# Cross-attention and feed-forward on eight cores: probabilities turned by DVE in 32x32 blocks and moved inside SBUF

## The chip, the cores and the metric

The kernel runs on one Trainium2 chip, on all 8 of its cores, each with its own part of the tokens; the cores exchange nothing. The time is the device time of the slowest core in microseconds (us). The engines of a core are PE (TensorE, matmuls and transposes), DVE (VectorE), ACT (ScalarE), POOL (GpSimd) and SP (SyncE, which here only issues transfers). Each runs its own list of steps strictly in order; they are tied together by semaphores.

## The reference

Everything is float32. x is 4 x 2048 x 512, the context 4 x 128 x 512; there are 16 heads of 32 columns.

```python
q, k, v = ln(x) @ w_q.T + b_q, ctx @ w_k.T + b_k, ctx @ w_v.T + b_v      # ln: layer norm without weights
attn = softmax(q_h @ k_h.T * 32 ** -0.5)                                  # per head h, over 128 keys
x = x + (attn @ v_h, heads side by side) @ out_w.T + out_b
h = ln(x) @ weight @ aux_weight1 @ aux_weight2
x = x + tanh(h + bias)
```

## The kernel before

Each core takes half a batch: 1024 tokens as four tiles t = 0..3 of 256 tokens, and a tile is two sub-tiles of 128 tokens. Matmuls whose precision matters are done in three passes over a high and a low part of each operand ("hi" is a rounding copy, "lo" the difference), so a product of 128 x 512 by 512 x 512 is 12 matmuls. Scores and contexts use the heads' 32 rows or columns as four parts of the array.

The steps have names, and each engine has a written list of them (ORDER); LOADS is the order in which SP issues the loads. A name is step.tile.number.

- PE: XT turns the normalised x, Q makes queries (four a tile), S the scores of half the heads (half 0 or 1), T turns the probabilities of one unit (below), X makes the contexts of a half, O the output projection of a sub-tile, Z turns the second layer norm's result, F is the feed-forward product. K, KT, V are for keys and values. WH and W fold the three feed-forward weights into one (W.0 is the first product, W.1 the second). HOLD keeps PE at work until the first data are there.
- A unit n is one of 8 parts of a tile's scores: a half and one of four heads' groups, 4 slots of 128 tokens x 128 keys, in all 128 partitions (tokens) x 512.
- DVE: max (maxima of a unit), rec (reciprocals of the sums), xstat/xnorm and ystat/ynorm (layer norms), xlo, qlo, clo, zlo, flo, lo (low parts), res (residual and its statistics), arg (F plus bias), copy, res2, vals (values plus bias).
- ACT: exp (four exps of a unit, each with its row sums), xhi, qhi, chi, zhi, fhi, hi (high parts), tanh, copy.
- POOL: norm (probabilities of a unit times the reciprocals, in place), xrstd/yrstd, bias, some lo, xnorm, ynorm and res2.
- SP: loads, then the nine stores.

The way of a unit is S, max, exp, rec, norm, T, copy, X. T (`transpose_probs`) does four PE transposes of 128 x 128 into one PSUM bank; copy (`copy_probs_t`, 18 on DVE, 14 on ACT) brings the bank to `probs_t` in SBUF, where keys are the partitions, and X (`context`) streams it against the values. There is one buffer `probs` and one `probs_t` for each half, so exp of a tile waits until the tile before has been read, and a copy until X of the tile before is done. S needs all exps of the half before, as there is one set of score banks. PE's other results go round four banks in PE's order (`dense_banks`).

The set of loads is 10.8 MB, mostly 256 KB each (x by 512 KB); SP issues them at the start without waiting.

Of the kernel before, what the change touches and what calls it, by code (L numbers as in the profile page):

```python
# [60 lines left out]
w0.0 w1.0 w0.1 w1.1 x0 w0.2 bq w1.2 w1.3 w2.3 w0.3 w2.0 wk.1 ctx wk.0 w2.1 wk.2 wk.3 w2.2 wo.1 wq.2 bk wo.2 wq.0  # L61
wv.1 x1 wq.1 wq.3 wv.2 wo.0 bf x2 bv wv.3 wv.0 wo.3 bo x3
# [3 lines left out]
        HOLD.0.0 HOLD.0.1 WH.0.0 W.0.0 WH.0.1 HOLD.0.2 W.0.1 WH.0.2 W.0.2 WH.0.3 W.0.3 XT.0.0 XT.0.1 K.0.0 K.0.1  # L66
        K.0.2 K.0.3 W.1.0 W.1.1 W.1.2 KT.0.0 W.1.3 Q.0.0 Q.0.1 Q.0.2 Q.0.3 XT.1.0 XT.1.1 S.0.0 Q.1.0 Q.1.1 Q.1.2
        Q.1.3 XT.2.0 XT.2.1 S.0.1 T.0.0 V.0.0 Q.2.0 Q.2.1 T.0.1 T.0.2 S.1.0 T.0.3 T.0.4 T.0.5 T.0.6 T.0.7 Q.2.2
        Q.2.3 X.0.0 X.0.1 S.1.1 T.1.0 T.1.1 O.0.0 O.0.1 T.1.2 T.1.3 T.1.4 Z.0.0 S.2.0 XT.3.0 XT.3.1 F.0.0 T.1.5
        T.1.6 T.1.7 Q.3.0 Q.3.1 Q.3.2 X.1.0 X.1.1 S.2.1 T.2.0 T.2.1 O.1.0 O.1.1 T.2.2 Z.0.1 S.3.0 Z.1.0 T.2.3 Q.3.3  # L70
# [6 lines left out]
        hi.wv.3 qhi.0.0 fhi.1.3 qhi.0.1 qhi.0.2 hi.wo.3 qhi.0.3 xhi.1.0 xhi.1.1 hi.wv.0 exp.0.0 exp.0.1 qhi.1.0
        exp.0.2 qhi.1.1 exp.0.3 qhi.1.2 qhi.1.3 xhi.2.0 xhi.2.1 exp.0.4 exp.0.5 exp.0.6 exp.0.7 qhi.2.0 qhi.2.1
        copy.0.2 copy.0.1 hi.wo.1 copy.0.3 exp.1.0 exp.1.1 exp.1.2 exp.1.3 qhi.2.2 qhi.2.3 chi.0.0 chi.0.1 exp.1.4
        exp.1.5 exp.1.6 exp.1.7 copy.1.2 zhi.0.0 copy.1.3 xhi.3.0 xhi.3.1 exp.2.0 exp.2.1 copy.1.5 copy.1.6 copy.1.7  # L80
        tanh.0.0 qhi.3.0 exp.2.2 exp.2.3 qhi.3.1 qhi.3.2 chi.1.0 chi.1.1 exp.2.4 exp.2.5 exp.2.6 exp.2.7 copy.2.2
# [5 lines left out]
        hi.w1.0 hi.w0.1 hi.w1.1 lo.w1.1 xstat.0.0 lo.w0.2 lo.w1.2 xnorm.0.1 xnorm.0.0 lo.w1.3 lo.w2.3 hi.w2.0
        lo.w0.3 lo.w2.0 lo.wk.1 lo.ctx.0 lo.wk.0 hi.wk.2 lo.w2.1 lo.wk.2 flo.0.0 flo.0.1 lo.w2.2 flo.0.2 flo.0.3
        xlo.0.0 xlo.0.1 flo.1.0 hi.wq.2 kbias.0.0 xstat.1.0 lo.wq.1 flo.1.1 lo.wq.3 hi.wv.1 lo.wq.2 xnorm.1.0
        lo.wq.0 xnorm.1.1 hi.wo.0 klo.0.0 xstat.2.0 flo.1.2 hi.wv.2 flo.1.3 qlo.0.0 qlo.0.1 qlo.0.2 qlo.0.3 xlo.1.0  # L90
        xlo.1.1 max.0.0 max.0.1 max.0.2 xnorm.2.0 max.0.3 lo.wv.1 lo.wv.3 xnorm.2.1 qlo.1.0 qlo.1.1 rec.0.0 rec.0.1
        xstat.3.0 qlo.1.2 qlo.1.3 rec.0.2 rec.0.3 max.0.4 max.0.5 max.0.6 xlo.2.0 xlo.2.1 copy.0.0 max.0.7 rec.0.4
        vals.0.0 rec.0.5 rec.0.6 xnorm.3.1 qlo.2.0 qlo.2.1 rec.0.7 max.1.0 max.1.1 copy.0.4 copy.0.5 rec.1.0 max.1.2
        max.1.3 copy.0.6 copy.0.7 rec.1.1 rec.1.2 rec.1.3 qlo.2.2 qlo.2.3 clo.0.0 clo.0.1 copy.1.0 max.1.4 max.1.5
        max.1.6 max.1.7 rec.1.4 res.0.0 ystat.0.0 copy.1.1 ynorm.0.0 res.0.1 ystat.0.1 copy.1.4 zlo.0.0 rec.1.5
        rec.1.6 rec.1.7 max.2.0 max.2.1 xlo.3.0 rec.2.0 xlo.3.1 arg.0.0 max.2.2 max.2.3 rec.2.1 qlo.3.0 qlo.3.1
        rec.2.2 rec.2.3 clo.1.0 clo.1.1 qlo.3.2 max.2.4 copy.2.0 max.2.5 max.2.6 max.2.7 rec.2.4 rec.2.5 res.1.0
        ystat.1.0 copy.2.1 res.1.1 ystat.1.1 rec.2.6 rec.2.7 max.3.0 max.3.1 zlo.0.1 zlo.1.0 rec.3.0 copy.2.3
        max.3.2 max.3.3 qlo.3.3 copy.2.4 rec.3.1 rec.3.2 arg.0.1 arg.1.0 rec.3.3 copy.2.5 copy.2.7 ynorm.1.1 clo.2.0
        copy.3.1 max.3.4 max.3.5 clo.2.1 zlo.1.1 rec.3.4 max.3.6 max.3.7 rec.3.5 res.2.0 ystat.2.0 res.2.1 ystat.2.1  # L100
        rec.3.6 rec.3.7 res2.1.0 arg.1.1 copy.3.3 copy.3.5 copy.3.6 ynorm.2.0 clo.3.0 clo.3.1 zlo.2.0 res.3.0
        ystat.3.0 res.3.1 ystat.3.1 ynorm.3.0 ynorm.3.1 arg.2.0 zlo.2.1 arg.2.1 zlo.3.0 zlo.3.1 res2.2.1 arg.3.0
        arg.3.1 arg.3.2 res2.3.1 res2.3.2
""",
    "gpsimd": """
        lo.w1.0 lo.w0.0 lo.w0.1 xrstd.0.0 lo.wk.3 xrstd.1.0 xrstd.2.0 lo.wv.2 lo.wv.0 norm.0.0 norm.0.1 norm.0.2
        lo.wo.2 xrstd.3.0 lo.wo.3 norm.0.3 norm.0.4 norm.0.5 norm.0.6 norm.0.7 lo.wo.0 lo.wo.1 bias.0.0 norm.1.0
        norm.1.1 norm.1.2 norm.1.3 bias.0.1 bias.1.0 xnorm.3.0 norm.1.4 yrstd.0.0 yrstd.0.1 bias.1.1 norm.1.5
        norm.1.6 norm.1.7 norm.2.0 ynorm.0.1 norm.2.1 norm.2.2 norm.2.3 bias.2.0 res2.0.0 yrstd.1.0 ynorm.1.0
# [677 lines left out]
```

## Time and profile before

| what | us |
|---|---|
| median of 3 runs (lowest to highest) | 153.79 (153.72 to 154.01) |
| the profiled execution | 155.16 |
| its span, first to last instruction of the slowest core | 153.4 |
| spans of the 8 cores | 150.6 to 153.4 |
| busy: PE / DVE / ACT / POOL | 144.4 / 112.5 / 93.5 / 79.7 |
| loads' stretch | about the first 39 us |
| PE's transposes of probabilities, busy | 16.3 |
| exps, first to last | 45.3 to 122.8 |

The profiled execution's own time is a little above its span, as the program's start and end lie around it; a profiled run is also a little longer than a plain one. Busy times of pipelined instructions overlap: the pace of an operation is read from how far apart starts stand when several follow in a row, and is shorter than the duration of one.

### The profile page before, as it was taken

Reading aid. Unit: us, or ns where it says so; the run is one execution under the profiler, and the core shown is the slowest. Engines: PE = TensorE matmul, PEld = TensorE weight load, DVE = VectorE, ACT = ScalarE, POOL = GpSimd, SP = SyncE. Lnnn points to the kernel's source line nnn. Section 1 sums busy time; section 2 is a strip of 40 time slices with the busy share of each in tenths; the row PEclk is TensorE's granted clock in tenths of the full one; section 3 lists DMA queues with packets and bytes.
Section 4 is the critical chain, followed back from the end, with each engine's and each line's share of the span. In section 5 each row is a group of like instructions: output and inputs, shape, how many; then the busy total and the mean of one; then the engine's idle time right before and its main releaser. Section 6 shows DMA issues by size and latency. Waiting matters only on the chain.

```text
span 153.4 us, 3516 instructions; the slowest of 8 cores (150.6 to 153.4 us)
## 1 busy us (share of the span) xinstructions
PE 144.4 (94%) x1254; PEld 123.3 (80%) x1254; DVE 112.5 (73%) x239; ACT 93.5 (61%) x349; POOL 79.7 (52%) x78
## 2 busy tenths in 40 slices
PE   7979969999999899999999999999999999999980
PEld 7858846889999789978888979898878885888870
DVE  0299869699889896869987629889449977575641
ACT  4025375174569979994987995959647927105130
POOL 1462002020530599999939929199870557934130
PEclk9999999999999999999999999999999999999999
DMA  5999999999000000000000000100010010100113
GB/s 140 214 303 289 308 334 308 350 265 279 19 6 0 4 0 0 4 0 4 2 0 0 4 0 6 71 0 6 0 68 4 0 67 2 73 0 0 68 68 137
DMA packets 6784, 13.06 MB, mean 85 GB/s; under 512 B 880, under 2 KB 1136, under 8 KB 6768
## 3 DMA queue, kind: packets, MB, share of 16 engines
q1 hardware_dynamic: 6768, 12.85, 27.4%
q8 instruction: 10, 0.16, 0.4%
q14 instruction: 6, 0.05, 0.1%
HBM read 10.75 MB, written 2.10 MB: 84 GB/s over the span
## 4 chain that ended last, share of the span: by engine, by line
PE 57%; POOL 15%; DMA 9%; SPq 5%; ACT 5%; DVE 4%; issue 3%; DVEq 0%; POOLq 0%
PE ps L584 38%; DMA w_raw<-in_w 7%; POOL probs L395 6%; PE ps L692 6%; PE ps L682 5%; SPq L363 4%; PE ps L606 4%; PE ps L703 4%; POOL wo_lo L275 3%; ACT probs L421 3%; POOL x_sb L318 2%; DMA out_y<-work 2%; POOL xn L282 1%; POOL wk_lo L275 1%; DVE st L534 1%
## 5 line engine op out<-in xcount | busy, mean ns | idle before, releaser
L421 ACT ACTIVATE probs<-ps,neg_max 128x128 f32<-128x128 f32 x128 | 45.0, 404 | 6.1 <-DVE neg_max L491 6.1
L395 POOL TENSOR_TENSOR probs<-probs,rden 128x512 f32<-128x512 f32 x32 | 33.2, 1060 | 18.6 <-DVE rden L496 18.6
L421 ACT ACTIVATION_READ_ACCUMULATOR probs<-ps,neg_max 128x1 f32 x128 | 31.3, 245 | 0.0
L491 DVE TENSOR_REDUCE neg_max<-ps 128x4 f32<-128x512 f32 x32 | 20.3, 678 | 0.9 <-PE ps L682 0.9
L584 PE MATMUL ps<-xn_t,wq_hi 128*128 128x256 f32 x128 | 19.0, 282 | 0.0
L584 PE MATMUL ps<-wo_hi,ctx_o 128*128 128x512 f32 x64 | 16.9, 396 | 0.2 <-ACT ctx_o L429 0.2
L584 PEld LDWEIGHTS ps<-xn_t,wq_hi 128*128 128x128 f32 x128 | 16.7, 188 | 0.2
L692 PE MATMUL ps<-ident,probs 128*128 128x128 f32 x128 | 16.3, 274 | 0.1
L692 PEld LDWEIGHTS ps<-ident,probs 128*128 128x128 f32 x128 | 14.3, 141 | 1.2 <-DVE q L511 0.2
L584 PEld LDWEIGHTS ps<-wo_hi,ctx_o 128*128 128x128 f32 x64 | 11.7, 188 | 2.7 <-issue 0.4
L682 PEld LDWEIGHTS ps<-keys,q 32*128 32x128 f32 x384 | 11.4, 186 | 2.4 <-issue 2.4
L682 PE MATMUL ps<-keys,q 32*128 32x128 f32 x384 | 12.5, 274 | 0.3 <-ACT probs L421 0.3
L511 DVE SCALAR_TENSOR_TENSOR q<-ps,b_q,q 128x256 fp32r<-128x256 f32 x16 | 7.3, 478 | 7.2 <-ACT q L442 7.2
L386 POOL TENSOR_TENSOR rstd<-ve,minus_half 128x2 f32<-128x2 f32 x4 | 3.7, 936 | 16.1 <-DVE ve L539 16.1
L341 DVE COPY probs_t<-ps 128x512 f32<-128x512 f32 x18 | 11.9, 680 | 0.0
L341 ACT COPY probs_t<-ps 128x512 f32<-128x512 f32 x14 | 8.3, 633 | 5.9 <-PE ps L692 5.9
L525 DVE TENSOR_TENSOR work<-ps,b_f 128x512 f32<-128x512 f32 (+1 forms) x9 | 5.6, 629 | 7.3 <-issue 3.6
L270 ACT CAST w_hi<-w_raw 128x512 fp32r<-128x512 f32 x8 | 5.0, 623 | 9.8 <-DMA w_raw<-in_w_t 7.6
L330 POOL TENSOR_TENSOR work<-work,x_sb 128x512 f32<-128x512 f32 x5 | 6.5, 1298 | 8.4 <-ACT work L453 8.4
L448 ACT CAST zn_t_hi<-ps 128x512 fp32r<-128x512 f32 x6 | 3.5, 588 | 11.3 <-PE ps L606 11.3
L318 POOL TENSOR_TENSOR x_sb<-x_sb,b_o 128x512 f32<-128x512 f32 x8 | 10.2, 1292 | 0.0
L584 PE MATMUL ps<-xn_t,wq_lo 128*128 128x256 f32 x64 | 10.1, 279 | 0.0
(107 smaller groups left out, 306.5 us busy)
## 6 DMA issues: line engine op xcount, KB each, us to landing
w_raw<-in_w SPq DMA_DIRECT2D x8, 256.0 KB, 7.9
x_sb<-in_x SPq DMA_DIRECT2D x4, 512.0 KB, 13.0
out_y<-work SPq DMA_DIRECT2D x7, 256.0 KB, 2.5
w_raw<-in_w_t SPq DMA_DIRECT2D x4, 256.0 KB, 6.3
wk_raw<-in_wk_t SPq DMA_DIRECT2D x4, 256.0 KB, 11.0
wo_raw<-in_wo_t SPq DMA_DIRECT2D x4, 256.0 KB, 11.8
...
```

Of the source, the lines that this page charges most:

```text
L275: eng.tensor_tensor(lo[w][:, part], raw[w][:, part], hi[w][:, part].bitcast(F32), ALU.subtract).then_inc(whole_lo[w] if w in WHOLE else w_ ...
L318: eng.tensor_tensor(x_sb[t][:, s], x_sb[t][:, s], b_o[:], ALU.add).then_inc(biased, 1)
L330: eng.tensor_tensor(work[:, s, cols], work[:, s, cols], x_sb[t][:, s, cols], ALU.add).then_inc(out_done[n], 1)
L341: copy(probs_t[half][:, :, h], bank("T", t, n).rearrange("p (c t) -> p c t", c=CH)).then_inc(copied[n], 1)
L363: sp.dma_start(raw[w][:, int(k)], weight_in[w][int(k)]).then_inc(in_w[w][int(k)], 16)
L395: nc.gpsimd.tensor_tensor(probs[:, n], probs[:, n], rden[:, n].unsqueeze(2).to_broadcast([P, SLOTS, KEYS]), ALU.mult).then_inc(norm_done, 1)
L421: last = nc.scalar.activation(probs[:, n, i], by_slot(ps[:, SCORE_BANKS[n % HG]])[:, i], ACT.Exp, bias=neg_max[:, n, i:i + 1], accum_out=d ...
L491: nc.vector.tensor_reduce(neg_max[:, n], by_slot(ps[:, SCORE_BANKS[n % HG]]), AX.X, ALU.max, negate=True).then_inc(max_done, 1)
L511: nc.vector.scalar_tensor_tensor(out=q[t % 2][LO][:, c], in0=bank("Q", t, c)[:, 0:TOK], scalar=b_q[:, c:c + 1], in1=q[t % 2][HI][:, c].bit ...
L584: last = nc.tensor.matmul(dst, lhs(a, k), rhs(b, k), start=(j == 0 and k == 0), stop=(j == len(passes) - 1 and k == C - 1))
L682: last = nc.tensor.matmul(by_slot(ps[:, SCORE_BANKS[h]])[:, i], q[t % 2][a][rows, CH * half + c, s * P:(s + 1) * P], keys[b][rows, CH * ha ...
L692: last = nc.tensor.transpose(by_slot(dst)[:, i], probs[:, n, i], ident[:])
```

## The change

The four transposes of T and the copies are dropped. DVE turns a unit in place in 32x32 blocks (`turn`, step tp): each block of 32 tokens x 32 keys becomes 32 keys x 32 tokens, still in the partitions of its tokens' block. SP then moves each of the 4 x 4 blocks of partitions to where its keys belong: 16 transfers for each half and tile (`move`), from 32 partitions to 32 partitions, 512 values (2 KB) each, 64 KB a transfer. X waits for all 16 and reads the columns of a token chunk in three dimensions (`by_token`), 32 columns at a stretch. The layout of `probs` is changed for that (by half, key block, head group, slot, 32 columns), so exp writes and norm works in runs of 32 columns. Exp of the next tile's half waits for the moves of this one. `bank("T", ...)` leaves the round of PSUM banks.

All orders are new, LOADS too: x0 comes first, keys and queries come ahead of most other weights, W.1 stands behind the first scores, and SP has an order in which moves and stores stand together. xnorm.3.0 and three ynorm stand on DVE instead of POOL.

```diff
 LOADS = """
-w0.0 w1.0 w0.1 w1.1 x0 w0.2 bq w1.2 w1.3 w2.3 w0.3 w2.0 wk.1 ctx wk.0 w2.1 wk.2 wk.3 w2.2 wo.1 wq.2 bk wo.2 wq.0
-wv.1 x1 wq.1 wq.3 wv.2 wo.0 bf x2 bv wv.3 wv.0 wo.3 bo x3
+x0 w0.0 w1.0 wk.1 w0.1 w1.1 w0.2 ctx wk.3 wk.2 w1.2 w0.3 wk.0 bq w1.3 w2.1 wq.2 wq.1 wq.0 wq.3 bk x1 bo w2.0 wo.3
+w2.3 wv.3 wv.1 w2.2 wo.1 wo.0 bf wv.0 x2 bv wo.2 wv.2 x3
...
     "tensor": """
+        HOLD.0.0 HOLD.0.1 HOLD.0.2 XT.0.0 XT.0.1 WH.0.0 W.0.0 WH.0.1 W.0.1 WH.0.2 W.0.2 WH.0.3 K.0.0 K.0.1 K.0.2
+        K.0.3 W.0.3 KT.0.0 Q.0.0 Q.0.1 Q.0.2 Q.0.3 S.0.0 XT.1.0 XT.1.1 W.1.0 W.1.1 S.0.1 W.1.2 W.1.3 Q.1.0 Q.1.1
+        Q.1.2 Q.1.3 S.1.0 V.0.0 X.0.0 XT.2.0 XT.2.1 S.1.1 Q.2.0 Q.2.1 Q.2.2 Q.2.3 X.0.1 XT.3.0 XT.3.1 S.2.0 O.0.0
+        O.0.1 Q.3.0 Q.3.1 Q.3.2 Q.3.3 S.2.1 Z.0.0 Z.0.1 X.1.0 F.0.0 F.0.1 X.1.1 S.3.0 O.1.0 O.1.1 X.2.0 S.3.1 Z.1.0
+        X.2.1 Z.1.1 F.1.0 F.1.1 O.2.0 O.2.1 X.3.0 X.3.1 Z.2.0 O.3.0 O.3.1 Z.2.1 F.2.0 Z.3.0 Z.3.1 F.2.1 F.3.0 F.3.1
+        F.3.2
...
+    "sync": """
+        move.0.0 move.0.1 move.1.0 move.1.1 move.2.0 move.2.1 store.0.0 store.0.1 move.3.0 move.3.1 store.1.0
+        store.1.1 store.2.0 store.2.1 store.3.0 store.3.1 store.3.2
...
-                probs_t = [sb("probs_t0", [P, CH, HG, TOK])]
+                probs_t = [sb("probs_t0", [P, BLOCKS, HG, SLOTS, BLOCK])]
...
-        probs = sb("probs", [P, UNITS, SLOTS, KEYS])
+        probs = sb("probs", [P, HALVES, BLOCKS, HG, SLOTS, BLOCK])
...
-        def copy_probs_t(eng, copy, t, n):
...
+        def unit(n):
+            half, h = divmod(n, HG)
+            return probs[:, half, :, h]
+
+        def wait_moved(eng, half, t):
+            if t >= 0:
+                eng.wait_ge(moved[half], 16 * BLOCKS * BLOCKS * (t + 1))
...
+            def move(t, half):
+                wait(sp, ready["X"], HALVES, t - 1, half)
+                wait(sp, turned, HALVES, t, half)
+                for to in range(BLOCKS):
+                    for at in range(BLOCKS):
+                        sp.dma_start(probs_t[half][BLOCK * to:BLOCK * (to + 1), at],
+                                     probs[BLOCK * at:BLOCK * (at + 1), half, to]).then_inc(moved[half], 16)
...
-                wait(act, ready["T"], UNITS, t - 1, n)
+                wait_moved(act, n // HG, t - 1)
...
+            def turn(t, n):
+                wait(dve, norm_done, UNITS, t, n)
+                last = nc.vector.transpose(unit(n).rearrange("p b i k -> p b (i k)"),
+                                           unit(n).rearrange("p b i k -> p b (i k)"))
+                if n % HG == HG - 1:
+                    last.then_inc(turned, 1)
...
-            def transpose_probs(t, n):
...
+            def by_token(ap, c):
+                return ap[:, :, SUB * c:SUB * (c + 1)].rearrange("p b s k -> p s b k")
...
-                for n in range(half * HG, (half + 1) * HG):
-                    wait(pe, copied[n], 1, t, 0)
+                wait_moved(pe, half, t)
...
-                                                probs_t[half][:, c, h], start=True, stop=True,
+                                                by_token(probs_t[half][:, :, h], c), start=True, stop=True,
```

## Rows read from the trace of the kernel before

**Rows 1.** The page's head and its part 1: busy us, share, instructions.
```profile
span 153.4 us, 3516 instructions; the slowest of 8 cores (150.6 to 153.4 us)
PE 144.4 (94%) x1254; PEld 123.3 (80%) x1254; DVE 112.5 (73%) x239; ACT 93.5 (61%) x349; POOL 79.7 (52%) x78
```

**Rows 2.** Busy time by stretch: stretch, length, each engine's busy us, granted clock, DMA.
```profile
43.00:77.00 34.00, 33.52 (x405) 29.99 (x405) 29.54 (x66) 29.41 (x140) 26.27 (x24) 1.00 0.01 2
77.00:115.00 38.00, 37.91 (x413) 32.25 (x411) 26.81 (x63) 29.57 (x128) 27.47 (x26) 1.00 0.05 16
115.00:130.00 15.00, 15.00 (x148) 12.12 (x143) 13.09 (x28) 10.10 (x41) 6.59 (x7) 1.00 0.05 19
```

**Rows 3.** The chain that ended last, in order: start us, us, what.
```profile
1.10 0.05 issue
1.15 0.43 SPq L363
...
43.08 1.52 PE ps L682 x48
...
85.85 4.24 PE ps L584 x36
...
110.73 2.18 PE ps L692 x20
...
127.75 1.91 PE ps L703 x32
...
130.41 8.47 PE ps L584 x36
...
149.45 0.79 DVE work L330 x2
```

**Rows 4.** PE's timeline, its last line: start us, us, instruction, how many.
```profile
148.19 0.63 PE L584 MATMUL ps<-wf_hi,xn_t 128*128 128x256 f32 x4
```

**Rows 5.** Groups by line and shape: busy us, mean ns of one, idle before.
```profile
L395 POOL TENSOR_TENSOR probs<-probs,rden 128x512 f32<-128x512 f32 x32 | 33.2, 1060 | 18.6 <-DVE rden L496 18.6
...
L275 POOL TENSOR_TENSOR wo_lo<-wo_raw,wo_hi 128x512 fp32r<-128x512 f32 x4 | 5.1, 1286 | 0.0
```

**Rows 6.** DVE's timeline: start us, us, instruction and how many in a row.
```profile
46.42 0.54 DVE L282 TENSOR_SCALAR xn<-x_sb,mv,rstd 128x512 f32<-128x512 f32 x1
46.87 0.68 DVE L491 TENSOR_REDUCE neg_max<-ps 128x4 f32<-128x512 f32 x1
...
53.03 0.86 DVE L511 SCALAR_TENSOR_TENSOR q<-ps,b_q,q 128x256 fp32r<-128x256 f32 x2
...
66.10 1.28 DVE L341 COPY probs_t<-ps 128x512 f32<-128x512 f32 x2
...
72.02 2.47 DVE L491 TENSOR_REDUCE neg_max<-ps 128x4 f32<-128x512 f32 x4
74.42 0.16 DVE L496 RECIPROCAL rden<-den 128x4 f32<-128x4 f32 x1
74.52 0.69 DVE L544 TENSOR_TENSOR x_sb<-ps,x_sb 128x512 f32<-128x512 f32 x1
...
76.32 0.69 DVE L341 COPY probs_t<-ps 128x512 f32<-128x512 f32 x1
```

**Rows 7.** ACT's timeline, with what ended the idle time before an instruction.
```profile
19.86 0.62 ACT L270 CAST wk_hi<-wk_raw 128x512 fp32r<-128x512 f32 x1 [1.80 <-DMA wk_raw<-in_wk_t]
...
36.43 0.62 ACT L270 CAST wv_hi<-wv_raw 128x512 fp32r<-128x512 f32 x1 [1.03 <-DMA wv_raw<-in_wv_t]
...
54.66 0.37 ACT L421 ACTIVATE probs<-ps,neg_max 128x128 f32<-128x128 f32 x1 [1.20 <-DVE neg_max L491]
...
56.04 0.38 ACT L421 ACTIVATE probs<-ps,neg_max 128x128 f32<-128x128 f32 x1
```

**Rows 8.** SP's stores: ns min/median/max, first and last start; below it, landing.
```profile
L370 SPq DMA_DIRECT2D out_y<-work x9: 332/332/431, 96.2 to 150.3; - x9
DMA to landing us min/median/max: 2.4/2.5/2.6
```

More of the change, by code:

```diff
@@ L43 @@
 UNITS = HALVES * HG
+BLOCK = 32
+BLOCKS = P // BLOCK
 EPS = 1e-5
@@ L65 @@
     "tensor": """
[L66 to L70, printed above, removed]
@@ L77 @@
[L77 to L81, printed above, removed]
@@ L85 @@
+        chi.2.0 exp.3.4 exp.3.5 exp.3.6 zhi.1.0 exp.3.7 zhi.1.1 chi.2.1 tanh.1.0 tanh.1.1 chi.3.0 chi.3.1 zhi.2.0
+        zhi.2.1 zhi.3.0 zhi.3.1 tanh.2.0 tanh.2.1 tanh.3.0 tanh.3.1 tanh.3.2
 """,
     "vector": """
[L87 to L89 removed]
@@ L90 @@
[L90 to L103, printed above, removed]
+        xstat.0.0 xnorm.0.0 xnorm.0.1 lo.w0.0 lo.w1.0 hi.wk.1 lo.wk.1 hi.w1.1 lo.w0.1 lo.w1.1 hi.ctx.0 xlo.0.0
+        hi.w0.2 xlo.0.1 hi.wk.3 lo.w1.2 lo.ctx.0 lo.wk.2 hi.w1.3 hi.wk.0 lo.wk.3 lo.wk.0 lo.w1.3 lo.w0.3 lo.w2.1
@@ new lines @@
+        lo.wq.1 lo.wq.0 kbias.0.0 xstat.1.0 flo.0.0 flo.0.1 flo.0.2 flo.0.3 xnorm.1.1 klo.0.0 qlo.0.0 qlo.0.1
+        qlo.0.2 xnorm.1.0 qlo.0.3 lo.w2.0 max.0.0 max.0.1 lo.wv.3 lo.wv.1 rec.0.0 max.0.2 max.0.3 rec.0.1 xstat.2.0
+        rec.0.2 tp.0.0 tp.0.1 xlo.1.0 xlo.1.1 rec.0.3 max.0.4 max.0.5 max.0.6 tp.0.2 tp.0.3 max.0.7 rec.0.4 rec.0.5
+        flo.1.0 xnorm.2.1 flo.1.1 flo.1.2 tp.0.4 xnorm.2.0 rec.0.6 rec.0.7 flo.1.3 qlo.1.0 qlo.1.1 tp.0.5 tp.0.6
+        tp.0.7 lo.wv.2 max.1.0 max.1.1 max.1.2 max.1.3 qlo.1.2 qlo.1.3 rec.1.0 vals.0.0 xstat.3.0 tp.1.0 rec.1.1
@@ new lines @@
+        rec.1.2 rec.1.3 clo.0.0 xlo.2.0 xlo.2.1 max.1.4 max.1.5 tp.1.1 tp.1.2 tp.1.3 rec.1.4 max.1.6 max.1.7 qlo.2.0
+        qlo.2.1 qlo.2.2 xnorm.3.0 xnorm.3.1 rec.1.5 tp.1.4 rec.1.6 qlo.2.3 rec.1.7 clo.0.1 xlo.3.0 xlo.3.1 max.2.0
+        tp.1.5 tp.1.6 tp.1.7 res.0.0 max.2.1 ystat.0.0 rec.2.0 max.2.2 max.2.3 rec.2.1 res.0.1 ystat.0.1 tp.2.0
+        tp.2.1 rec.2.2 rec.2.3 ynorm.0.0 qlo.3.0 qlo.3.1 ynorm.0.1 qlo.3.2 qlo.3.3 max.2.4 tp.2.2 tp.2.3 max.2.5
+        max.2.6 rec.2.4 zlo.0.0 zlo.0.1 rec.2.5 tp.2.4 max.2.7 tp.2.5 rec.2.6 arg.0.0 rec.2.7 arg.0.1 clo.1.0 tp.2.6
@@ L104 @@
+        res2.3.1 res2.3.2
 """,
     "gpsimd": """
[L106 to L109, printed above, removed]
@@ L364, in _, with store @@
             stores = [0] * SUB
-            for t in range(TILES):
-                for n in range(SUB + (t == TILES - 1)):
-                    s, cols = part(t, n)
-                    stores[s] += 1
-                    wait(sp, out_done[n], 1, t if n < SUB else 0, 0)
-                    sp.dma_start(out[t, :, s, cols], work[:, s, cols]).then_inc(stored[s], 16)
+            def store(t, n):
+                s, cols = part(t, n)
+                stores[s] += 1
+                wait(sp, out_done[n], 1, t if n < SUB else 0, 0)
+                sp.dma_start(out[t, :, s, cols], work[:, s, cols]).then_inc(stored[s], 16)
+            def move(t, half):
[5 more added lines that the diff above has]
+                                     probs[BLOCK * at:BLOCK * (at + 1), half, to]).then_inc(moved[half], 16)
+            run = {"store": store, "move": move}
+            for name, t, n in steps_of("sync"):
+                run[name](t, n)
             for s in range(SUB):
```

64 lines of the change are left out of this document (33 added, 31 removed).

## The prediction

> **What bounds the kernel now.** I read the busy shares first, then busy time by stretch, then the chain of waits, then the groups by line, and last the four engines' timelines for the pace of each operation. The span is 153.4 us; PE is busy for 94% of it and DVE for 73% [rows 1]. By stretch, from 43 to 130 us PE is busy 86.4 of 87 us at a granted clock of 1.00, while DVE has 69.4, ACT 69.1 and POOL 60.3 [rows 2]. So in the body of the kernel nothing but PE's own work sets the pace. The chain says the same: from 78 us on it is nearly all PE, product after product without a hole [rows 3]. The end is a tail behind PE's last product, which ends at 148.19 + 0.63 = 148.8 [rows 4]: 4.6 us of tanh argument, tanh, sum and store.
>
> Four lengths on PE are needed, all from the chain [rows 3]: a score step S of 48 matmuls takes 1.5 us; a product of twelve 512-column matmuls (O, F, W, V) 2.75 (a little under 8.47 / 3); a product of twelve 256-column ones (Q) 1.42 (4.24 / 3); the contexts of a tile 1.91, so 0.95 for a half. Twenty transposes of probabilities take 2.18, so a step T of four takes 0.44.
>
> **What goes.** 32 steps T at 0.44 are 14.0 us of PE. They lie in the packed stretch, so all of it is on the path; were PE to stay packed, the span would fall by just that. The 18 copies on DVE (0.68 alone, 1.28 for two, so 0.60 in a row [rows 6]) and the 14 on ACT go too.
>
> **What is moved: the start.** The new orders do x0, keys and queries first and put the second fold (W.1, four products, 10.9 us) behind the first scores. Before, the first S ends at 43.08 + 1.52 = 44.6 us [rows 3]. Now the last thing it needs is wq.3, which in units of 256 KB is the 20th load instead of the 29th. The 15th load (wk.0) landed at 19.8 us and the 36th (wv.3) at 36.4 [rows 7], so 0.79 us each, and the 20th lands at about 23.8. Then ACT's cast (0.62), POOL's two differences in a row (1.29 each [rows 5], lo.wq.3 and lo.wq.2), four Q (5.7) and S (1.5): 23.8 + 0.6 + 2.6 + 5.7 + 1.5 = 34.2. PE's own work up to there (XT, W.0, K, KT, Q, S) is 22.3 us from about 9.5, so 31.8: the loads end last. I take 34.3, which is 10.3 us earlier; some of that is only order, since W.1 still has to be done.
>
> PE's work behind that S is 12 Q, 7 S, 6 XT, 4 W, V, 8 X, 8 O, 8 Z and the F of four tiles, 98.7 us. Packed to the end this gives a span of 34.3 + 98.7 + 4.6 = 137.6. That is the floor.
>
> **What is added on DVE.** The turn of 32x32 blocks of one unit (128x512, 4 bytes) is not in the trace. From below the nearest row is the normalising TENSOR_SCALAR, 0.45 from start to start; from above two passes of a normal operation, 1.20. I take 0.60, the pace of the copy that it replaces and of the maxima (2.47 for four [rows 6]), because these run over the same 512 columns. Between the first maximum and the last turn DVE's new order holds 32 max and 32 turns at 0.60 (19.2 each), 32 reciprocals at 0.10, 24 other 128x512 operations at 0.60 (14.4), 12 qlo at 0.39, 8 normalisations at 0.46, 4 residuals with their statistics at 1.80 and 2 xstat at 1.7, these [rows 6] (xstat as an estimate from the residual's row): 74.9 us. xnorm.3.0 and three ynorm come over from POOL and are in this. Against it PE has about 80 us of work before X.3.1 (98.7 less what follows), and by the same counting ACT has 61 (44 of them exps) and POOL 47 (33 of them norm). So DVE, which had a fifth of its time free, is as full as PE, and both stand in fixed order with waits on each other. Walking the orders against each other I find DVE waiting some 4 us, mostly in tile 0 where it follows the exps one unit at a time (four exps of a unit take 1.38 [rows 7]). So the last turn ends at 34.3 + 79 = 113.3. PE then has holes: for vals behind V.0.0 (1.3), for Z.1.0 behind ynorm.1.0 (3), and small ones.
>
> **What is added on SP.** Each half needs 16 transfers of 64 KB, from one set of 32 partitions to another. An issue takes 0.33 [rows 8] and 0.05 lies between two [rows 3], so the last starts 15 x 0.38 = 5.7 after the turn; a store of 128 or 256 KB lands 2.4 us after its issue begins [rows 8]. Together 8.1. From below, it cannot be under 2.4; from above, if each transfer waited for the one ahead, 16 x 2.4 = 38. I take 8.1, nearest to loads that were issued at that pace and landed many at a time. SP has nothing else to issue by then but nine stores; 128 issues are 49 us of its time. The cover for each move is the PE work between the turn and X, 3 to 11 us more than needed by my walk, but for X.3.1, where there is none: the 8.1 stand on the path. New waits: exp of the next tile, same half, waits on the move (ACT queues casts and other exps behind it, and S behind those); by the walk it has 0 to 2 us to spare. Stores of tile 0 stand behind move.2.1 and ahead of move.3.0 on SP; both have room.
>
> The exps now write, the normalisation on POOL now reads, and X now streams, runs of 32 columns. No row shows these forms; nothing to gain is likely as the elements are the same, and at worst 0.3 a step on POOL (1.06 against 1.29 for its other operation [rows 5]), doubled X (7.4 on PE, which has about 8 free): I take nothing.
>
> **The sum.** First S ends at 34.3; DVE to the last turn 79.0; move 8.1; X.3.1 0.95; so 122.4 instead of 129.6 (the X of tile 3 before, 127.75 + 1.91 [rows 3]). What follows is the same set of steps in both orders (Z.2, O.3, F.2, Z.3, F.3 and the tail) and took 153.4 - 129.6 = 23.8. Span 146.2, that is 7.2 less. The profiled run took 155.16, 1.8 over its span; the median of the plain runs is 153.79, so 146.6.
>
> **Rivals.** Times here are the span, and 0.4 more for the median of plain runs.
> A. DVE isn't the bound, the orders fit and PE stays packed: 137.6, so 138.0. For it: the old orders left PE 0.6 us of holes in 87. Against: 79 of 80 us on DVE.
> B. Slower: a turn takes two passes, 1.20. DVE gets 32 x 0.60 = 19.2 more on the path: 165.4, so 165.8. It decides from 0.60 + 7.2 / 32 = 0.83 a turn. Against: every DVE row over 512 columns without a clash runs at 0.60 or below [rows 6].
> C. Slower: a transfer over a quarter of the partitions has a quarter of the rate, so that 64 KB take the 0.79 of a 256 KB load. A half then takes 12.6 and the transfers run without pause from the first turn (44.7 by the walk: 34.3, a maximum, four units of exps, a difference and a unit on POOL, a turn): 44.7 + 8 x 12.6 + 2.4 + 0.95 + 23.8 = 172.7, so 173.1. It decides from 0.63 a transfer: (153.4 - 44.7 - 2.4 - 0.95 - 23.8) / 128. For it: no transfer in the rows has fewer than 128 partitions. Against: 0.79 for 256 KB is a fourfold reserve, and half of it is enough.
> The Trainium skill, page "SBUF — State Buffer", section "Door 1: The DMA port swizzle", says that a range of 32 partitions reaches 8 of the 16 ports, half of them, and gives 189 GB/s for it. By that 64 KB would be an estimated 0.35, just under the issue pace, and the sum would stay; were reading and writing to take turns, 0.69, and the change would lose. No row here shows either.
> D. Slower: the start does not move, because the loads needed come no earlier (x0 first delays the fold's weights): the first S stays at 44.6, and 156.5 follows, so 156.9. Against: nine units fewer ahead of it.
>
> **Chances.** Forecast 0.62 (142 to 152), A 0.19, B 0.08, C 0.06, D 0.05. Range 139.5 to 157: it takes in D and most of A, which hardly comes without any hole, and leaves out B and C, 0.14, and a little of A. Two runs of this kernel can be told apart from about 0.2%. Faster 0.79 (A and the forecast but for its last 0.02), same 0.02, slower 0.19 (B, C, D).
>
> **What would show it.** Right: the first S ends near 34; PE busy under 92% with its holes ahead of Z.1.0 and X.3.1; DVE over 85% busy; a turn near 0.68 alone; the 16 issues of a move within 6 to 7 us; X.3.1 waiting on DMA. Wrong: a turn over 0.83 alone in a row, exps waiting on the move for more than 2 us each, or PE packed to the end.

## The result: 8% slower, and SP's queue is what the kernel now waits for

The change takes 166.17 us (median of four, 165.74 to 171.01; the profiled execution, of which the rows of this section are, 165.74) against 153.75 before; the ratio is 1.0795, 95% interval 1.0758 to 1.0832. The prediction of 146.6 had the wrong sign, and the time lies above its range of 139.5 to 157. (Executions that a lower clock on one die made longer, the slowest of these four among them, are left out of the ratio and of the times below, which leaves most experiments with one; where only such an execution was profiled, the rows are of a core that kept its clock.) In every run the device time stands 1.7 to 1.9 us above the span of its slowest core.

The page of the changed kernel, head, part 1 and the granted clock of part 2:

```profile
span 163.9 us, 3322 instructions; the slowest of 8 cores (161.1 to 163.9 us)
PE 138.2 (84%) x1126; PEld 113.6 (69%) x1126; DVE 121.7 (74%) x255; ACT 87.6 (53%) x337; POOL 71.1 (43%) x74
PEclk9978999999999999999999999999659996599999
```

PE lost 6 us of work but is busy only 84% instead of 94% [rows 1]; no computing engine reaches DVE's forecast 85% either. Who is full then? Part 4 says it, the shares of the chain of waits by engine and by line:

```profile
SPq 43%; PE 21%; DVE 11%; DMA 11%; ACT 6%; issue 4%; POOL 1%; DVEq 0%; ACTq 0%
SPq L386 35%; PE ps L613 17%; DMA x_sb<-in_x 7%; SPq L371 6%; ACT probs L443 5%; DMA probs_t<-probs 4%; DVE probs L581 3%; DVE neg_max L512 2%; PE ps L635 1%; PE ps L727 1%; POOL w_lo L280 1%; DVE q L532 1%; PE ps L711 1%; DVE xn_t L527 1%;
```

Before, the chain was PE's from 78 us on [rows 3]. Now 35% of it are the issues of the moves on SP (L386). SP's timeline (start us, us, instruction, how many in a row) and the row of that line (ns min/median/max) with those who wait for it and the time to landing:

```profile
46.87 67.54 SPq L386 DMA_DIRECT2D probs_t<-probs  x96
114.46 1.07 SPq L378 DMA_DIRECT2D out_y<-work  x2
115.62 20.78 SPq L386 DMA_DIRECT2D probs_t<-probs  x32
136.45 25.52 SPq L378 DMA_DIRECT2D out_y<-work  x7
```

```profile
L386 SPq DMA_DIRECT2D probs_t<-probs x128: 507/575/1803, 46.9 to 135.8; - x128
  ACT probs L443: 19.2, 6
  ACT ctx_o L451: 6.2, 3
  PE ps L727: 3.7, 1
...
DMA to landing us min/median/max: 1.9/2.0/3.4
```

SP issues from 46.87, the moment the first half is turned, to 136.4 almost without a pause: in 89.6 us it waits for a turn only 3.3 us. An issue takes 0.575 us where the stores' row before said 0.332 [rows 8]; with the 0.05 between two that is 0.62, and a few issues of 1.4 to 1.8 bring the mean to 0.66. Exps wait for moves in 6 places, 19.2 us together. The landing stays at 2.0 us (3.4 at most), so nothing queues up behind SP: the transfers are moved as fast as they are issued.

The end, PE's timeline (a bracket is idle time and its cause):

```profile
117.68 1.08 PE L635 MATMUL ps<-ident,work 128*128 128x128 f32 x4 [5.31 <-DVE work L317]
118.69 1.94 PE L727 MATMUL ps<-probs_t,vals 128*32 128x256 f32 x16
...
133.19 1.07 PE L727 MATMUL ps<-probs_t,vals 128*32 128x256 f32 x16
137.99 1.93 PE L727 MATMUL ps<-probs_t,vals 128*32 128x256 f32 x16 [3.72 <-DMA probs_t<-probs]
```

X.3.1 starts at 137.99 where X of tile 3 had been over at 129.7 [rows 3]. So the time adds up along SP: first issue 46.9, last issue 135.8, landing 2.0 and 0.1, X.3.1 1.9, and 24.0 for the rest of the span: 163.9.

### The profile page after: what moved, and what is told of

Read it like the earlier page. It is cut to its first block, busy times and chain, and to the rows that moved or that the text cites. A ratio compares the mean times of both kernels' runs of the same rounds, so it can differ in the third digit from the quotient of the medians.

```text
span 163.9 us, 3322 instructions; the slowest of 8 cores (161.1 to 163.9 us)
## 1 busy us (share of the span) xinstructions
PE 138.2 (84%) x1126; PEld 113.6 (69%) x1126; DVE 121.7 (74%) x255; ACT 87.6 (53%) x337; POOL 71.1 (43%) x74
## 4 chain that ended last, share of the span: by engine, by line
SPq 43%; PE 21%; DVE 11%; DMA 11%; ACT 6%; issue 4%; POOL 1%; DVEq 0%; ACTq 0%
SPq L386 35%; PE ps L613 17%; DMA x_sb<-in_x 7%; SPq L371 6%; ACT probs L443 5%; DMA probs_t<-probs 4%; DVE probs L581 3%; DVE neg_max L512 2%; PE ps L635 1%; PE ps L727 1%; POOL w_lo L280 1%; DVE q L532 1%; PE ps L711 1%; DVE xn_t L527 1%; SPq L378 1%
## 5 line engine op out<-in xcount | busy, mean ns | idle before, releaser
L443 ACT ACTIVATE probs<-ps,neg_max 128x128 f32<-128x128 f32 x128 | 45.2, 405 | 20.4 <-DMA probs_t<-probs 19.2
L417 POOL TENSOR_TENSOR probs<-probs,rden 128x512 f32<-128x512 f32 x32 | 33.6, 1062 | 28.5 <-DVE rden L517 28.5
L581 DVE STREAM_TRANSPOSE probs<-probs 128x512 f32<-128x512 f32 x32 | 20.9, 684 | 0.0
L613 PE MATMUL ps<-wo_hi,ctx_o 128*128 128x512 f32 x64 | 17.7, 411 | 0.0
L727 PE MATMUL ps<-probs_t,vals 128*32 128x256 f32 x128 | 10.3, 447 | 7.4 <-DMA probs_t<-probs 3.7
L711 PEld LDWEIGHTS ps<-keys,q 32*128 32x128 f32 x384 | 11.4, 186 | 5.0 <-issue 4.6
L613 PEld LDWEIGHTS ps<-wo_hi,ctx_o 128*128 128x128 f32 x64 | 12.3, 196 | 2.7
L411 POOL TENSOR_TENSOR rstd<-ve,minus_half 128x1 f32<-128x1 f32 x8 | 4.9, 612 | 20.8 <-DVE ve L576 20.8
L475 ACT ACTIVATE work<-work 128x512 f32<-128x512 f32 (+1 forms) x9 | 5.2, 584 | 15.6 <-DVE work L546 15.6
L727 PEld LDWEIGHTS ps<-probs_t,vals 128*32 128x32 f32 x128 | 3.9, 121 | 11.9 <-issue 9.0
L565 DVE TENSOR_TENSOR x_sb<-ps,x_sb 128x512 f32<-128x512 f32 x8 | 5.5, 682 | 7.1 <-PE ps L613 7.1
L323 POOL TENSOR_TENSOR x_sb<-x_sb,b_o 128x512 f32<-128x512 f32 x8 | 10.1, 1289 | 0.0
L613 PE MATMUL ps<-xn_t,wq_lo 128*128 128x256 f32 x64 | 10.1, 279 | 0.0
L635 PE MATMUL ps<-ident,work 128*128 128x128 f32 x24 | 5.0, 354 | 5.3 <-DVE work L317 5.3
L517 DVE RECIPROCAL rden<-den 128x4 f32<-128x4 f32 x32 | 4.9, 164 | 6.1 <-ACT probs L443 5.9
```

Of the source, the lines that this page charges most:

```text
L323: eng.tensor_tensor(x_sb[t][:, s], x_sb[t][:, s], b_o[:], ALU.add).then_inc(biased, 1)
L417: nc.gpsimd.tensor_tensor(unit(n), unit(n), by_row, ALU.mult).then_inc(norm_done, 1)
L443: last = nc.scalar.activation(unit(n)[:, :, i], scores, ACT.Exp, bias=neg_max[:, n, i:i + 1], accum_out=den[:, n, i:i + 1])
L581: last = nc.vector.transpose(unit(n).rearrange("p b i k -> p b (i k)"), unit(n).rearrange("p b i k -> p b (i k)"))
L613: last = nc.tensor.matmul(dst, lhs(a, k), rhs(b, k), start=(j == 0 and k == 0), stop=(j == len(passes) - 1 and k == C - 1))
L635: last = nc.tensor.transpose(dst[:, c * P:(c + 1) * P], src[:, c * P:(c + 1) * P], ident[:])
```

## The experiments

Two theories stood after the result. Theory I: the issue itself has a price on SP, whatever it carries. Theory D: the data path over 32 partitions is slow, as rival C had it, and SP only shows it. All edits are against the changed kernel.

**Fewer bytes, same issues.**

```diff
-                        sp.dma_start(probs_t[half][BLOCK * to:BLOCK * (to + 1), at],
-                                     probs[BLOCK * at:BLOCK * (at + 1), half, to]).then_inc(moved[half], 16)
+                        heads = slice(0, 1) if t else slice(0, HG)
+                        sp.dma_start(probs_t[half][BLOCK * to:BLOCK * (to + 1), at, heads],
+                                     probs[BLOCK * at:BLOCK * (at + 1), half, to, heads]).then_inc(moved[half], 16)
```

> From the second tile on, each of the moves carries one head of the four (16 KB instead of 64 KB, still 32 partitions to 32 partitions, 512 B a partition instead of 2 KB); the other heads keep the first tile's values, so three quarters of the bytes of 96 moves are left out. Theory I (SyncE bounds: an issue costs its 0.57 us whatever it carries): the issues stay at 0.55 to 0.6 us and the time at 163 to 167 us. Theory D (the rate of the data path over 32 partitions bounds, rival C as predicted): the pitch falls with the bytes to 0.35 us or less, and the time falls to 147 to 153 us.

Measured: 165.0 us. The row of the moves:

```profile
L387 SPq DMA_DIRECT2D probs_t<-probs x128: 507/591/1860, 45.6 to 137.8; - x128
```

From the second tile on a quarter of the bytes, the same issues, the same time (165.7 to 166.5 for the change). Theory D falls.

**Same bytes, half, a quarter and twice the issues.**

```diff
-                    for at in range(BLOCKS):
-                        sp.dma_start(probs_t[half][BLOCK * to:BLOCK * (to + 1), at],
-                                     probs[BLOCK * at:BLOCK * (at + 1), half, to]).then_inc(moved[half], 16)
+                    for at in range(0, BLOCKS, 2):
+                        sp.dma_start(probs_t[half][BLOCK * to:BLOCK * (to + 1), at:at + 2],
+                                     probs[BLOCK * at:BLOCK * (at + 1), half, to // 2 * 2:to // 2 * 2 + 2]).then_inc(moved[half], 16)
```

> The same bytes in half the issues: 8 moves a half, each of 128 KB over 32 partitions (4 KB a partition). The blocks land at the wrong places, nothing else is changed. Theory I: an issue still costs about 0.57, so 8 take 5 us and SyncE has 64 x 0.62 = 40 us of moves instead of 80; the first exponentials of a half no longer wait more than 2 us, and the time falls to 147 to 153 us. Theory D: an issue now costs twice as much or the landing grows by the bytes (over 4 us), and the time stays at 162 to 167 us.

Measured: 150.32 us, spans of 145.9 to 148.5. The row of the moves, who waits for it, and the landing, of a core that took 147.9:

```profile
L386 SPq DMA_DIRECT2D probs_t<-probs x64: 507/592/1824, 45.6 to 119.3; - x64
...
  ACT probs L443: 2.5, 1
...
DMA to landing us min/median/max: 2.3/2.4/3.9
```

The quarter carries a whole 256 KB in one transfer (`probs_t[half][32 to ..]` from `probs[32 to .., half]`):

> A quarter of the issues for the same bytes: 4 transfers of 256 KB a half, 32 partitions of 8 KB each, each staying on its partitions (the blocks are not brought to their partitions). Theory I: with 4 issues of 0.58 a half is moved 2.4 us of issue and 2.5 to 3.5 us of landing after its last turn, no exponential waits for a move and TensorE is the bound as it was with half the issues: 146 to 150 us, at most 3 us less than with half the issues. Theory D (bytes): 150 us or more, with landings of 5 us.

Measured: 149.77 us. No exp waits for a move; the row and the landing:

```profile
L385 SPq DMA_DIRECT2D probs_t<-probs x32: 507/594/1764, 44.2 to 115.8; - x32
...
DMA to landing us min/median/max: 3.1/4.2/5.3
```

The landing is longer than the 2.5 to 3.5 us expected, and at this size the bytes do show in the issue: the four of a half take 0.51, 0.58, 0.73 and 1.35 us one after the other (medians over the cores), 0.80 on average, which the row's median hides.

Twice the issues, each of two heads:

```diff
+                        for heads in (slice(0, 2), slice(2, HG)):
+                            sp.dma_start(probs_t[half][BLOCK * to:BLOCK * (to + 1), at, heads],
+                                         probs[BLOCK * at:BLOCK * (at + 1), half, to, heads]).then_inc(moved[half], 16)
```

> Every move is cut in two of 32 KB (two heads each): 256 issues for the same bytes and the same result. Theory I: 16 x 2 x 0.69 us (0.575 of issue, 0.05 between, and the share of the 1.8 us ones that the changed kernel shows) = 22 us for a half instead of 11, so the seven halves that follow one another on SyncE put on 11 us each: 166 + 78 = 235 to 250 us. Theory D: the same bytes take the same time, 164 to 170 us.

Measured: 245.93 us, inside theory I's 235 to 250.

```profile
L387 SPq DMA_DIRECT2D probs_t<-probs x256: 507/591/1699, 47.2 to 216.2; - x128
```

With 16, 32, 64 or 128 KB, in rows of 512 B to 4 KB, an issue costs the same. The two medians, 0.575 and 0.591, go with the core and not with the load: in each of these runs the cores 1, 3, 5 and 7 show the first and the others the second. Down to 8 issues a half their number moves the time: 245.9, 165.7 and 150.3 us for 32, 16 and 8. The step to 4, where a half carries the same bytes and is there no sooner (below), gains nothing clear: 149.8. The versions with 8 and 4 leave blocks at wrong places; whether the whole of the work can be done inside SBUF with so few issues has no run.

**Is it the shape?**

```diff
+                        sp.dma_start(probs_t[half][:, to, at], probs[:, half, to, at]).then_inc(moved[half], 16)
```

> The same 128 moves of 64 KB inside SBUF, but each over all 128 partitions (512 B a partition) and staying on its partition, so the blocks are not brought to their partitions. Theory I1 (what is dear is the issue of any transfer inside SBUF): issues stay at 0.57 us and the time at 164 to 167 us. Theory I2 (the shape of 32 partitions is dear): issues fall to the 0.33 us of the stores, which go over 128 partitions, and the time to 147 to 153 us. Theory I3 (an issue is paid by its rows, 128 here instead of 32): issues grow beyond 1 us and the time beyond 190 us.

Measured: spans of 162.0 to 165.7 on the cores with a clock of 0.94 and over, so times of 164 to 167 (the whole executions took 170.2 and 174.1, with cores below that clock); issues of 0.586 or 0.601 us by core, 0.464 at the least. So it is not the 32 partitions; I1 holds.

**Is it the target, the source, or that issues stand in a row?** The stores had cost 0.33. Two runs change one end of the transfer only. The first writes into a scratch in DRAM, from the second tile on:

```diff
+                            sp.dma_start(scratch[half][BLOCK * at:BLOCK * (at + 1), to],
+                                         probs[BLOCK * at:BLOCK * (at + 1), half, to].rearrange(
+                                             "p h i k -> p (h i k)")).then_inc(moved[half], 16)
```

> From the second tile on each of the 16 transfers of a half goes from the same 32 partitions into DRAM instead of into the other buffer (64 KB, 2 KB a partition as before); the contexts of these tiles are made from the first tile's probabilities, so what is left out is the bringing over. It measures the price of an issue by target alone. Theory T (the nearest row was the wrong one: an issue into SBUF is dear, an issue into DRAM costs the 0.33 us of the stores): issues 0.30 to 0.36 us, a half 16 x 0.38 + 2.5 = 8.6 us, SyncE not bound, 149 to 153 us. Theory R (one issue right behind another is dear, whatever its target; the stores were cheap because they stood alone): issues 0.5 to 0.6 us, 162 to 167 us.

The second reads from an input in DRAM:

```diff
+                        sp.dma_start(probs_t[half][BLOCK * to:BLOCK * (to + 1), at].rearrange("p h i k -> p (h i k)"),
+                                     x[t, BLOCK * at:BLOCK * (at + 1), to % SUB]).then_inc(moved[half], 16)
```

> Each of the 128 transfers reads its 64 KB (32 rows of 2 KB) from an input in DRAM instead of from the probabilities, into the same 32 partitions of the same buffer; the probabilities are not brought over. It measures the price of an issue by its source alone. Theory T (what ends in SBUF is dear): issues 0.5 to 0.6 us as for moves inside SBUF, and 162 to 168 us. Theory S (only SBUF to SBUF is dear): issues 0.30 to 0.45 us, 149 to 156 us. Theory R (back to back is dear): 0.5 to 0.6 us, as theory T; the run that goes to DRAM tells these two apart.

Measured: 155.54 us into DRAM (with the first tile's 32 moves inside SBUF), 152.77 from DRAM. The rows, the first two of the run into DRAM, the third of the other:

```profile
L388 SPq DMA_DIRECT2D probs_t<-probs x32: 563/576/1698, 46.1 to 67.0; - x32
L391 SPq DMA_DIRECT2D scratch<-probs x96: 303/424/1472, 69.2 to 127.6; - x96
```

```profile
L386 SPq DMA_DIRECT2D probs_t<-in_x x128: 310/419/1626, 44.5 to 124.3; - x128
```

In one kernel, from the same partitions and in the same shape, 0.576 into SBUF and 0.424 into DRAM; out of DRAM 0.419. For this shape theory S holds: both ends in SBUF are dear. Theory T, which had put 0.30 to 0.36 and 149 to 153 us on the run into DRAM, was too low: only the first issue of a half, which stands alone, takes 0.30 to 0.35 in most halves, those right behind another take 0.42. Inside SBUF the same step is from 0.51 to 0.575. So theory R has a share too: of the 0.24 us between a move's issue and a store's, some 0.15 go with the two ends and some 0.09 with standing in a row.

**The issues on two queues.** ScalarE takes 8 (then 5) of 16, each group where the half has just been turned (a step `mv` in its order; SyncE keeps the other pairs):

```diff
+            def move(t, half):
+                wait(act, ready["X"], HALVES, t - 1, half)
+                wait(act, turned, HALVES, t, half)
+                move_some(act, half, PAIRS[-ON_ACT:])
```

> The same 16 moves of 64 KB for a half, but 8 of them are issued by ScalarE on its own queue, each group at the place in ScalarE's order where the half has just been turned (in the run with half the issues ScalarE had gaps of 1 to 3 us there). Same result. Theory I, the price lies in the issuing engine: the issues on SyncE and on ScalarE stay at about 0.58 us each, side by side, a half is moved 8 x 0.62 + 2.0 = 7 us after its last turn as with half the issues, and what is lost is ScalarE's time, 64 x 0.6 = 38 us, half of it in gaps: 150 to 157 us. Theory Q (the price lies in something that both queues share, so that issues slow each other): they grow to about 1.1 us, a half still takes 10 to 12 us, ScalarE loses twice as much, and the time is over 165 us.

> As the run before it, with 5 of 16 moves on ScalarE and 11 on SyncE. Theory I: a half is moved 11 x 0.62 + 2.0 = 8.8 us after its last turn, SyncE has 88 x 0.69 = 61 us of issues (not bound any more), ScalarE 40 x 0.6 = 24 us more, mostly in its gaps: 149 to 154 us, about as fast as the kernel before. Theory Q: 163 us or more.

Measured: 195.7 to 197.7 us with 8, 177.8 with 5. Both expectations missed by far, in one step. The rows of the issues with 8, and ScalarE's timeline around one group:

```profile
L356 SPq DMA_DIRECT2D probs_t<-probs x64: 507/592/2075, 46.9 to 162.7; - x64
L356 ACTq DMA_DIRECT2D probs_t<-probs x64: 515/616/1523, 47.1 to 163.0; - x64
```

```profile
58.84 0.61 ACT L275 CAST wo_hi<-wo_raw 128x512 fp32r<-128x512 f32 x1
59.34 5.29 ACTq L356 DMA_DIRECT2D probs_t<-probs  x8
64.73 0.37 ACT L448 ACTIVATE probs<-ps,neg_max 128x128 f32<-128x128 f32 x1 [5.28 <-issue]
```

Side by side the issues keep their 0.59 and 0.62: the price lies in the engine that issues, and theory Q falls. But in every half ScalarE's next step, in six of the eight an exp, stands behind 5.1 us of issues or more; ahead of these six ScalarE stands 43.2 us in all, for the issues and for the turn that they wait for. ScalarE's gaps, which I had counted as room, are its waits in a loop (scores, exps, reciprocal, normalisation, turn, move, exps of the next tile), and I read the 30 us as that loop grown longer; no run takes the two parts apart. At 53% busy ScalarE had no room at that place.

**Over DRAM, with few issues.** Four writes of 32 partitions and one read of 1 MB for a half:

```diff
+                for at in range(BLOCKS):
+                    sp.dma_start(scratch[half][:, :, at].rearrange("b p f -> p b f"),
+                                 probs[BLOCK * at:BLOCK * (at + 1), half].rearrange("p b h i k -> p b (h i k)")).then_inc(
+                        bounced[half], 16)
+                sp.wait_ge(bounced[half], 16 * BLOCKS * (t + 1))
+                sp.dma_start(probs_t[half].rearrange("p a h i k -> p (a h i k)"),
+                             scratch[half].rearrange("b p a f -> (b p) (a f)")).then_inc(moved[half], 16)
```

> The blocks go over DRAM instead: per half four writes of 256 KB (32 partitions of 8 KB each) into a scratch in DRAM, a wait for them on SyncE, and one read of 1 MB into all 128 partitions; 5 issues a half instead of 16, twice the bytes. Theory I, issue term: a write to DRAM costs 0.33 us like the stores if the target decides, 0.57 if 32 partitions do; the read 0.4 to 0.6. SyncE has 2 to 3 us of issues and 2.4 to 3.5 us of waiting a half, the read lands 4 to 5 us after its issue (1 MB at the 300 GB/s that the loads reach is 3.5 us, and 1 to 1.5 of latency): a half is moved 9 to 11 us after its last turn, as late as a lone half of the changed kernel, but SyncE is free in half of that. Time 149 to 155 us. Theory D (bytes bound): twice the bytes, not below 165 us.

Measured: 169.6 us, ratio 1.104 (1.097 to 1.111). SP's timeline of one half:

```profile
47.30 2.87 SPq L388 DMA_DIRECT2D scratch<-probs  x4
53.65 0.34 SPq L392 DMA_DIRECT2D probs_t<-scratch  x1
```

The read lands 5.7 us after its issue (median), so the half is there 12.0 us after 47.30. SP has room by then (behind the first half it waits some 30 us for turns), and yet the kernel is no faster. Theory I's price missed; theory D's bound of 165 came out, but D had fallen with the quarter of the bytes, and what the rows show is another thing: with SP's load gone the time stays, because a half is there as late as before. What this points to is how long after its last turn a half is there. The slowest core also had a low clock here (0.81, 167.8 us); two cores at 0.946 took 160.6 and 162.3, as the changed kernel's do.

Writing each head as soon as it is turned, with four reads, is no better:

> Over DRAM as well, but each head is written as soon as it is turned (four writes of 256 KB over 128 partitions, rows of 512 B), and after the fourth landed four reads of 256 KB bring a half to its partitions (one for each 32 of them). Behind the last turn stand one write (0.4 us and 2.4 of landing) and four reads (4 x 0.5 us and 2.5 to 3.5 of landing): 7 to 8.5 us, and SyncE has 8 issues a half. Theory I: the exponentials wait less than 2 us each and the time is 147 to 152 us. Theory D: not below 163 us.

Measured: 173.3 to 175.2 us; landings of 4.5 us for the writes and 5.6 for the reads, not the 2.4 and 2.5 to 3.5 that I expected. The row of its writes:

```profile
L388 SPq DMA_DIRECT2D scratch<-probs x32: 513/610/1497, 40.8 to 129.1; - x32
```

One end of these is in DRAM, and still an issue takes 0.51 alone and 0.61 at the median, where a store of the same 256 KB from the same 128 partitions took 0.33 [rows 8]. What differs is that they go in 512 pieces of 512 B, the stores of 256 KB in 128 of 2 KB. So what theory S says holds for pieces of 2 KB; into DRAM, small pieces make an issue dear too.

**What the runs have in common.** The table has, by the prediction's own formula, (issues − 1) x (median issue + 0.05) + median landing, when a half is there, and beside it the median of what the trace shows from a half's first issue to its last landing; the formula leaves out the long issues.

| kernel | issues a half | a half is there after, by the formula, us | in the trace, us | exps wait for moves, us | time, us |
|---|---|---|---|---|---|
| quarter of the issues | 4 | 3 x 0.64 + 4.2 = 6.1 | 7.1 | 0 | 149.8 |
| half the issues | 8 | 7 x 0.64 + 2.4 = 6.9 | 7.3 | 2.5 | 150.3 |
| from DRAM | 16 | 15 x 0.47 + 2.5 = 9.5 | 10.1 | 11.7 | 152.8 |
| into DRAM | 16 | 15 x 0.47 + 1.8 = 8.9 (first tile 11.4) | 10.0 (first tile 12.1) | 11.7, of which 6.6 on the first tile's moves | 155.5 |
| the change | 16 | 15 x 0.625 + 2.0 = 11.4 | 12.2 | 19.2 | 165.7 |
| over DRAM | 5 | 12.0 (timeline) | 12.2 | 15.9 | 169.6 |
| twice the issues | 32 | 31 x 0.64 + 1.9 = 21.8 | 22.5 | 73.9 | 245.9 |

At 7.1 us (7.0 to 7.3) the move is hidden, at 7.3 (6.7 to 8.6) but for one wait, from 10 on it is not. The order of the times follows that of the waits except over DRAM, where the low clock comes in.

**The clock.** In the changed kernel TensorE's granted clock falls behind its two long waits. To price that, matmuls of the unit matrix fill them, ahead of the wait of Z.1.0 and of X.3.1:

```diff
+                    keep_busy(dst, 32)
...
+                    keep_busy(dst, 24)
```

> The changed kernel with matmuls of the unit matrix put where TensorE stands idle longest: 32 of them ahead of Z.1.0 and 24 ahead of X.3.1, into banks that the next step overwrites; nothing else is changed. Theory K (the granted clock falls behind those waits and that costs the 2.1 us by which the stretch from X.3.1 to the end is longer than before): the clock in the last 28 us goes from 0.87 to 0.95 or more, that stretch from 25.9 to 24 us, and the time to 163.5 to 165 us. Rival (the clock there costs nothing, as the tail is set by DVE and ACT): 165.3 to 167 us.

Measured: 167.65 us, as the filling was too long (9.6 and 5.6 us; X.3.1 came at 141.86 instead of 137.99). But behind X.3.1 the clock stood. First the changed kernel's stretch from X.3.1 to the end (stretch, length, busy us of PE, PEld, DVE, ACT, POOL, granted clock), then that of this run:

```profile
137.90:163.90 26.00, 22.20 (x116) 17.52 (x116) 14.30 (x29) 5.46 (x10) 4.71 (x5) 0.89 0.15 56
```

```profile
141.80:165.80 24.00, 20.03 (x118) 16.06 (x116) 13.15 (x27) 5.43 (x10) 4.74 (x5) 0.99 0.15 55
```

From X.3.1 to the end 24.0 us instead of 26.0: theory K's size for that stretch, though its time for the whole wasn't reached. PE's busy time in it falls by the same 2.2 us. X.3.1 took 1.07 instead of 1.93; the 1.93 is the lower level, 1.2 GHz, which PE was granted after it had stood idle for 3.72 us. The changed kernel's row of X.3.1 alone:

```profile
137.99:139.85 1.86, 1.86 (x17) 0.64 (x17) 1.00 (x2) 0.00 (x0) 0.00 (x0) 0.50 0.12 45
```

No version that does the whole of the work beat the kernel before. What a move that no exp waits for would leave is the 149.8 us of the quarter of the issues, 2.6% under before.

## Why the prediction was wrong, step by step

- **The start** was right: first S ends at 35.0 (33.47 + 1.49 to the next start) against 34.3 said and 44.6 before. Rival D is out.
- **What goes, and the turn** were right. The X, exp and norm rows keep their durations (exp 405 ns, norm 1062, against 1060 before [rows 5]; an X matmul 379, median), and a turn takes 0.68 alone and 0.59 to 0.64 at its pace, against the 0.60 taken. Rival B is out. With half the issues the last turn ends at 113.63; the prediction said 113.3. In that kernel DVE is the fullest engine from 58 to 108 us, as the sum had made it (busy 47.4 of 50, PE 45.5), though its chain of waits runs mostly over PE there, so that DVE bounds it is not shown. Rival A, PE packed at 138.0, has no run for it: even with a quarter of the issues it was 149.8. Row of DVE with half the issues, the last three turns:

```profile
111.68 1.95 DVE L581 STREAM_TRANSPOSE probs<-probs 128x512 f32<-128x512 f32 x3
```

- **The move was the step that failed**, in one term: "an issue takes 0.33" was the stores' row [rows 8], which go from SBUF to DRAM, one at a time. Inside SBUF it is 0.575, so 15 x 0.38 became 15 x 0.625, with some of 1.4 to 1.8 on top. The landing, 2.4 said, was 2.0. So a half took 11.4 by that sum, and 12.2 in the trace, instead of 8.1, and the 128 issues took 85 us of SP's time instead of 49. A later sentence of the prediction, that the next tile's exp has "0 to 2 us to spare" at 8.1, then decides: exps wait, and the two halves' moves stand behind each other on SP.
- The **bound** that I gave for the move, 2.4 to 38 us, held the truth, but I chose within it by likeness of manner ("loads that were issued at that pace"), not of ends. And the loads were not issued at that pace. Their issue is in the prediction's own chain at 0.43 [rows 3]; with that the half is 15 x 0.48 + 2.4 = 9.6, near the end of what the exps had to spare. The first seven loads keep to that; all 38 together, from 0.73 to 27.66 us, take 0.71 each, with which the half is 13.0. From the eighth on their landings are 7 us and more, a backlog that the moves don't have, so 0.71 is not their price either; but the trace before held issues of twice the 0.33, some of 1.4 to 2.5 us among them, and two rows of it were enough for a warning:

```profile
L363 SPq DMA_DIRECT2D w_raw<-in_w x8: 426/682/739, 1.2 to 11.2; - x8
L363 SPq DMA_DIRECT2D wq_raw<-in_wq_t x4: 479/696/2527, 12.6 to 17.2; - x4
```

- **Rival C had the point right and the cause wrong.** The mean pace of 0.66 lies just past its border of 0.63 a transfer, and its sum with 0.66 instead of 0.79, 44.7 + 128 x 0.66 + 2.4 + 0.95 + 23.8 = 156.3, is short by what I had not counted: the first turn at 46.9 instead of 44.7, 3.3 us of waits for turns, 1.2 of stores in between, and X.3.1 at half the clock, 1.0. I had bound C to the rate of 32 partitions, found a fourfold reserve against it, and gave it 0.06. The same border could be passed by SP's issue; that had no chance of its own.
- On the ports cited there: with half the issues 128 KB follow each other at 0.64 us (205 GB/s) and the landing stays at 2.4, so a transfer of 64 KB never had to take 0.69. The Trainium skill, page "SBUF — State Buffer", section "Door 1: The DMA port swizzle", gives 189 GB/s for 32 partitions; no run here keeps one range of 32 partitions busy by itself, and the changed kernel's 64 KB in 0.66 us (99 GB/s) stay far below it.
- **The sum behind it** was right in its DVE term and in the rest, and near in its last link by luck. With half the issues it is 80.0 us from the end of the first S at 33.7 to the last turn, of which DVE is busy 75.7 (79.0 and 74.9 said), and behind X.3.1 the rest takes 23.1 (23.8 said). X.3.1 ends at 124.8 (122.4 said), but not behind the move: the last issue at 119.3 had landed by 121.7, and X.3.1 waited for PE's own O.2 and X.3.0 (the second line holds X.3.0 and X.3.1):

```profile
121.88 1.07 PE L613 MATMUL ps<-wo_hi,ctx_o 128*128 128x512 f32 x4
122.88 1.93 PE L727 MATMUL ps<-probs_t,vals 128*32 128x256 f32 x32
```

  The span is 147.9 there, 148.5 on the slowest core of the timed run, against 146.2. The time, 150.3, is 3.7 over 146.6; 1.4 of that is my step from span to median (0.4 taken, since the profiled execution of before was a slow one of its kernel; every run here has 1.8).
- **What would show it wrong** named the waits of exps on the move over 2 us each; they are there, 6 of 3.2 us on average. "16 issues within 6 to 7 us" was 10 to 11. Of the signs named for being right, the first S near 34, PE under 92% with holes ahead of Z.1.0 and X.3.1, and X.3.1 waiting on DMA came all the same; a late move makes these holes as well, so they could not tell right from wrong.

One rule of the Trainium skill names the bound that the changed kernel's rows show. Page "Perfetto Trace Analysis", section "What 'DMA-bound' means": a kernel can be bound by the DMA sequencer, when the issuing engine's track is solid with transfers, and that window is the making of descriptors, not the moving of data. SP's track here agrees, 128 issues with 3.3 us of waits among them. The section goes on that large descriptors are what matters then; inside SBUF rows of 512 B, 1 KB, 2 KB and 4 KB all gave 0.575 to 0.601 us, and it was the number of issues that counted, while into DRAM pieces of 512 B did cost more (0.61 us at the median).

What stays open: why an issue inside SBUF takes 0.15 us more than one in the same shape with an end in DRAM, and what the long ones are; no row shows what SP does in them. With 256 KB a transfer they come at the fourth of a half, inside SBUF (1.35 us) as into DRAM (1.3 us in the run over DRAM); with 64 KB the rows show no such order. Why the four reads and four writes over DRAM land so late was not followed up.
